# An audio tower on eight cores: ScalarE's activation tables loaded in other places

**Profile.** One profiled execution on the slowest core, in us unless ns is written; L12 is line 12 of the kernel. 1 busy time (PEld: TensorE's weight loads), 2 busy tenths in 40 slices (PEclk: granted clock), 3 DMA queues, 4 the chain that ended last, 5 costly groups with the idle time before them and its releaser, 6 DMA issues. The chain is left out here.

```text
span 1702.9 us, 30282 instructions; the slowest of 8 cores (1682.6 to 1702.9 us)
## 1 busy us (share of the span) xinstructions
PE 1475.4 (87%) x8111; PEld 1015.1 (60%) x8111; DVE 1033.0 (61%) x3391; ACT 690.5 (41%) x1329; POOL 387.7 (23%) x559
## 2 busy tenths in 40 slices
PE   7988999899996798987858989989998998777877
PEld 4656567675576555566644556556565566555755
DVE  5656743545346555434668978987986775443544
ACT  3244552226531155522424545544544553333132
POOL 2100001000011000000248755834844730000200
PEclk9998998999998899978979999999999999999889
DMA  6300000000001400000012212212131201000000
GB/s 174 91 1 1 1 1 1 1 1 1 1 1 43 150 2 2 1 1 1 1 25 65 81 65 70 85 59 65 36 114 36 48 20 58 13 13 13 1 1 3
DMA packets 28795, 57.36 MB, mean 34 GB/s; under 512 B 14648, under 2 KB 18488, under 8 KB 27096
## 3 DMA queue, kind: packets, MB, share of 16 engines
q1 hardware_dynamic: 13272, 42.94, 8.2%
q0 software_dynamic: 15360, 12.49, 3.2%
HBM read 50.36 MB, written 0.10 MB: 30 GB/s over the span
## 5 line engine op out<-in xcount | busy, mean ns | idle before, releaser
L469 PE MATMUL psum<-nothing_bf,ident_bf 124*124 124x248 bf16 x2324 | 305.9, 292 | 66.9 <-PEq L454 51.1
L469 PEld LDWEIGHTS psum<-nothing_bf,ident_bf 124*124 124x124 bf16 x2324 | 279.6, 149 | 86.1 <-issue 82.6
L2669 PE MATMUL psum<-hidden,tables 128*128 128x372 f32 x768 | 313.2, 492 | 16.4 <-issue 9.7
L2329 POOL DMA_INDIRECT gathered_rows<-in_rows,picked_keys x192 | 251.7, 1311 | 109.0 <-DVE weighed_rows L2339 53.1
L2679 ACT ACTIVATE hidden<-psum 128x372 f32<-128x372 f32 x384 | 181.7, 480 | 178.4 <-PE psum L2642 136.2
L2642 PE MATMUL psum<-score_parts,pair_of_keys 128*128 128x372 f32 x384 | 232.9, 609 | 7.0 <-PEq L454 7.0
L2722 DVE SCALAR_TENSOR_TENSOR hidden<-psum,hidden 128x372 f32<-128x372 f32 x384 | 204.0, 535 | 38.3 <-ACT hidden L2679 16.3
L2669 PEld LDWEIGHTS psum<-hidden,tables 128*128 128x128 f32 x768 | 128.1, 190 | 97.7 <-issue 72.0
L1038 POOL TENSOR_TENSOR probs_t_of_part<-probs_t_of_part,weights_shared 124x124 f32<-124x124 f32 x48 | 23.5, 494 | 383.0 <-ACT probs_t_of_part L964 366.8
L2642 PEld LDWEIGHTS psum<-score_parts,pair_of_keys 128*128 128x128 f32 x384 | 73.3, 192 | 52.3 <-issue 8.7
L463 ACT ACT_TABLE_LOAD x47 | 60.3, 1283 | 96.9 <-PEq L454 96.8
(11 more groups left out here) (579 smaller groups left out, 2572.8 us busy)
## 6 DMA issues: line engine op xcount, KB each, us to landing
tables<-in_tables SPq DMA_DIRECT2D x8, 2048.0 KB, 8.2
windows<-in_x SPq DMA_DIRECT2D x12, 504.0 KB
score_parts<-score_parts SPq DMA_DIRECT2D x48, 93.0 KB
gathered_rows<-in_rows,picked_keys POOLq DMA_INDIRECT x192
layer_weights<-in_layers SPq DMA_DIRECT2D x5, 480.0 KB, 3.8
tables<-in_pack_late SPq DMA_DIRECT2D x1, 1872.0 KB, 7.4
weights_own<-in_pack_own SPq DMA_DIRECT2D x1, 1718.0 KB, 11.2
expert_hidden<-in_mixture SPq DMA_DIRECT2D x1, 1152.0 KB, 13.0
```

The lines of the kernel that those rows point to most:

```text
L469: pe.matmul(self.bank(bank)[0:P, 0:2 * P], self.identb[:, :], self.still[:, :], start=True, stop=True)
L2329: pool.indirect_dma_start(row, None, self.dram["rows"], bass.IndirectOffsetOnAxis(ap=self.KEYS[:, i:i + 1], axis=0))\
L2669: pe.matmul(KV(u), self.TABLES[u // 2][:, 128 * c:128 * c + 128], PK(m), start=(c == 0), stop=(c == NC - 1)).then_inc(s["pv_ready"], 1)
```

**Starting point.**

- time, median of 3 runs: 1714.68 us (1698.62, 1714.68, 1721.97)
- time of the profiled execution: 1704.81 us
- its span, slowest core / fastest core: 1702.9 / 1682.6 us
- TensorE busy, share of the span: 1475.4 us, 87%
- VectorE: 1033.0 us, 61%
- ScalarE: 690.5 us, 41%, in 1329 instructions
- GpSimd: 387.7 us, 23%
- granted TensorE clock, mean of the slowest core: 0.941

**Task.**

```python
h = L0_tok(x)                       # softmax over a window of 9 tokens, scores with tanh
h = h + L0_attn(layernorm(h))       # relu attention
h = h + L0_ffn(layernorm(h))        # mixture of 8 experts and a shared one, exact gelu
h = h + L1_attn(layernorm(h))       # memory with phases (below)
h = h + L1_ffn(layernorm(h))        # experts of heads, gates by softmax
h = h + L2_attn(layernorm(h))       # plain softmax attention
h = h + L2_ffn(layernorm(h))        # product keys
h = h + L3_attn(layernorm(h))       # four inner layers (below)
h = h + L3_ffn(layernorm(h))        # attention, then a mixture of 8 experts with silu

# a mixture's routing
rw = softmax(x @ Wr); topw, topi = top_k(rw, 2); topw = topw / sum(topw)
# the memory
key_phase = tanh(tanh(x @ Wk1 + bk1) @ Wk2 + bk2) * PI      # query_phase likewise
mem_real = cumsum(cos(key_phase) * v); mem_imag = cumsum(sin(key_phase) * v)
gates = softmax(relu(x @ Wg1 + bg1) @ Wg2 + bg2)
# one inner layer
q = softmax(split(x @ Wq) * scale, axis=-1); k = softmax(split(x @ Wk) * scale, axis=-2)
x = x + einsum(q, einsum(k, v)) @ Wo + bo
x = x + gelu(layernorm(x) @ W1 + b1) @ W2 + b2
```

**Patch.**

`norm()` gets a parameter `then`: the table to load right behind the square root of its own block. Before, it did that only for jobs with Tanh, with Exp's table. `route()` gets one too, loaded behind the softmax's exponential. By these, the loads of Exp for the three routings, the four inner layers and the gates of the heads, of Gelu for the six mixtures that use it, and of Silu for the last one stand one block earlier. In the memory stage (which runs twice) the load of the sine table moves from ahead of the block's projections to behind their copies, ahead of the Abs; and Exp's table is loaded behind the last sine, and no longer in the block of the gate softmax. For the first routing it is loaded behind the sines of the phases. The last norm's Sqrt is loaded in the block ahead of it. The number of loads stays the same.

```diff
--- before.py
+++ after.py
@@ -479,7 +479,7 @@
     def norm(self, src, dst, groups, width, eps, center=True, gamma=None, beta=None, loads=None, turned=None, jobs=None, nt=None,
-             parts=None, behind=None):
+             parts=None, behind=None, then=None):
@@ -563,8 +563,8 @@
                 act.wait_ge(s["var_ready"], 1)
                 act.activation(stat, stat, ACT.Sqrt).then_inc(s["std_ready"], 1)
-                if any(ACT.Tanh in job for job in jobs or ()):
-                    self.tables(act, ACT.Exp)
+                if then is not None:
+                    self.tables(act, then)
                 if turned is not None:
@@ -1100,7 +1100,7 @@
             self.softmax_steps(block, x, groups, width, before, after)
-    def route(self, probs, eps):
+    def route(self, probs, eps, then):
@@ -1899,9 +1900,9 @@
         s, n = self.s, self.nt * P
         xs, gates = self.XS[:, :], self.GS[:, :]
-        self.norm(self.H, self.X, self.nt, D, 1e-5, parts=xs, jobs=[("t", self.wx("m0_r"), xs.bitcast(F32), self.RT, None)],
+        self.norm(self.H, self.X, self.nt, D, 1e-5, parts=xs, then=None if b == 0 else ACT.Exp, jobs=[("t", self.wx("m0_r"), xs.bitcast(F32), self.RT, None)],
                   behind=self.low_weights_and_sines if b == 0 else None)
-        self.route(self.RT, 0.0)
+        self.route(self.RT, 0.0, ACT.Gelu)
         w2 = self.w("m0_w2")
@@ -1967,6 +1968,7 @@
             act.wait_ge(s["phase_ready"], 1)
             act.activation(r[0:D, :], r[0:D, :], ACT.Sin, bias=self.w("half_pi")[0:D, :], scale=-1.0).then_inc(s["phase_ready"], 1)
+            self.tables(act, ACT.Exp)
@@ -1975,15 +1977,11 @@
         seq = lambda a: a.rearrange("p (q l) -> p q l", l=L)
         own = lambda a, j: a[:, L * j:L * j + L]
-        self.norm(self.H, self.X, self.nt, D, 1e-5, turned=self.XT,
+        self.norm(self.H, self.X, self.nt, D, 1e-5, turned=self.XT, then=ACT.Exp,
                   jobs=[("c", self.wx("h1_k1"), xt, self.C1, ACT.Tanh), ("c", self.wx("h1_q1"), xt, self.C2, ACT.Tanh)])
...
         MP, MV, MS = (self.PT[:, 2 * i:2 * i + 2, :].rearrange("p a l -> p (a l)") for i in range(3))
         with self.block() as block:
-
-            @block.scalar
-            def _(act):
-                self.tables(act, ACT.Sin)
@@ -2003,12 +2001,14 @@
                     act.wait_ge(s["out_done"], 1)
                     act.activation(self.OF[:, :], self.bank(6)[:, 0:D], ACT.Copy).then_inc(s["out_done"], 1)
+                self.tables(act, ACT.Sin)
                 for u in (k, q):
...
                     act.activation(u[0:D], u[0:D], ACT.Sin, bias=self.w("half_pi")[0:D, :], scale=-PI_DOWN).then_inc(s["phase_ready"], 1)
                     act.activation(u[D:128], u[D:128], ACT.Sin, scale=PI_DOWN).then_inc(s["phase_ready"], 1)
+                self.tables(act, ACT.Exp)
@@ -2165,7 +2165,7 @@
                     last = pe.matmul(second[:, n, :], self.C2[:, P * n:P * n + P], self.wx("f1_fc2"), start=True, stop=True)
                 last.then_inc(s["prod_ready"], 1)
-        self.norm(heads(self.A), heads(self.Y), NT * NH, HD, 1e-8, gamma=self.w("f1_fg"), beta=self.w("f1_fb"), turned=self.C1,
+        self.norm(heads(self.A), heads(self.Y), NT * NH, HD, 1e-8, gamma=self.w("f1_fg"), beta=self.w("f1_fb"), turned=self.C1, then=ACT.Exp,
                   jobs=[("t", self.wx("f1_fgate"), self.C1, self.GL2b, None)])
@@ -2779,7 +2779,7 @@
         xt = self.XT[:, 0:L]
         F = self.FW[i]
-        self.norm(self.R, self.X, NT, D, 1e-5,
+        self.norm(self.R, self.X, NT, D, 1e-5, then=ACT.Exp,
                   loads=(lambda sp: self.load_layer(sp, l + 1, 1 - i, s["loaded"]), 16), turned=self.XT,
@@ -2856,7 +2856,7 @@
                     last = pe.matmul(self.bank(5)[0:P, D * t:D * t + D], C1[0:D + 1, P * t:P * t + P], self.CW, start=True, stop=True)
                 last.then_inc(s["prod_ready"], 1)
-        self.norm(self.R, self.X, NT, D, 1e-5, turned=self.XT)
+        self.norm(self.R, self.X, NT, D, 1e-5, turned=self.XT, then=ACT.Gelu)
         self.mixture(self.R, self.XT, None, 128, lambda e, c: ([F[:, 192 + 128 * c:320 + 128 * c]],), None,
@@ -2953,16 +2953,17 @@
                 act.wait_ge(s["turned"], 1)
                 act.activation(self.C1[0:D, 0:LO], self.bank(0)[0:D, 0:LO], ACT.Copy).then_inc(s["copied_a"], 1)
+                self.tables(act, ACT.Sqrt)
...
                 dve.tensor_tensor(R, R, out, ALU.add).then_inc(s["step_dve"], 1)
         xs = self.XS[:, :]
-        self.norm(R, X, NO, D, 1e-6, center=False, gamma=self.w("f3_2"), parts=xs,
+        self.norm(R, X, NO, D, 1e-6, center=False, gamma=self.w("f3_2"), parts=xs, then=ACT.Exp,
                   jobs=[("t", self.wx("f3_r"), xs.bitcast(F32), self.RT[:, 0:NO], None)], nt=NO)
         RT = self.RT[:, 0:NO]
-        self.route(RT, 1e-9)
+        self.route(RT, 1e-9, ACT.Silu)
         w2, ch, wide = self.wx("f3_w2"), F3_WIDE // 2, E3 * F3_WIDE
```

**Forecast.** The kernel was taken as a row of short blocks with all engines meeting at each end, where only exposed table-load time costs. 1714.68 - 7.1 + 2.6 = 1710.2 us, taken as 1709.5, between 1699 and 1719.

**Outcome.** Run time stayed within half a per cent, up by 0.41%.

The changed kernel is 0.4% slower: 1711.31 us against 1710.02 us as the medians of 22 runs each. The ratio to the kernel before is 1.0041, with a 95% interval of 1.0022 to 1.0060, about 7 us. Some executions of either kernel ran in a slower state of the chip; the ratio compares the others, and so it is not the quotient of the two medians. The profiled execution after has a span of 1709.3 us.

The account below looks back on a forecast made before the run.

Parts of the forecast that it names:

- 7.1 us gained where loads left the block starts: Routings 2.0, gate softmaxes 2.2, inner mixtures 1.6, two large Gelu mixtures 0.4 each, last norm's Sqrt and Silu mixture 0.5 us.
- 2.6 us lost where the sine load came onto ScalarE's chain: Memory stage: the load between copies and Abs puts its full 1.28 us on the path, twice.
- VectorE's chain ends those blocks: Routing and gate softmax blocks: VectorE finishes last, so nearly all exposed load time (0.6 and 0.75 us) comes back.
- 4.2 us of gain in three routings and three gate softmaxes: Three routings at about 0.65 us each, 2.0 us; three gate softmaxes, two in the memory and one of the heads, 2.2.
- its strongest way to be wrong: Fixed-length TensorE fillers hold softmax blocks open; little of 7.1 us returns, sine loads cost 2.6: about 1717 us, no chance given.
- the 0.75 expected: Gate softmax: the load left 0.75 us exposed between the max's subtraction and the exponential, nearly all to be won.
- the estimate of 0.4 each: The two large Gelu mixtures: moving their table loads earlier was estimated to gain 0.4 us each.
- The inner layers were to win 1.6 us: Inner mixtures: TensorE waited 0.39 us for the first late Gelu; over four layers 1.6 us gained.
- The 0.5 us forecast for the last norm's square root and the Silu mixture: Last norm's Sqrt load and the Silu mixture's load, moved earlier: estimated gain 0.5 us together.

**Why the prediction had the sign wrong.**

The prediction took the time to fall by 0.3%, to 1709.5 us; the kernel became 0.4% slower. That the measured median, 1711.31 us, lies so near is luck: the forecast started from 1714.68 us, the median of three runs, where 22 runs of the same kernel gave 1710.02. (Its own sum gave 1710.2 us; the 0.7 us down to 1709.5 have no reason.) The forecast was two sums: 7.1 us gained where loads left the block starts, 2.6 us lost where the sine load came onto ScalarE's chain. Both sizes were wrong, in the same direction.

**The main cause is the sine load in the memory stage.** Moved alone, in the kernel before, it gave a ratio of 1.0039 (1.0010 to 1.0068); the whole change gave 1.0041 (1.0022 to 1.0060). With it alone moved, the two passes of the memory stage grew by 2.99 and 4.25 us, 7.24 together, as medians over the cores. On its own the ratio's interval would also allow a smaller loss; that the loss is this load's is read from the stages.

**The step that failed first: the cost of the sine load was counted as 2 x 1.28 us.** The mechanism was rightly seen: the load now stands ahead of the Abs, and VectorE waits for the last sine. The Abs came 1.42 and 1.40 us later behind the last copy, 2.82 together. The Trainium skill (ScalarE: Activation LUTs, section What ACT_TABLE_LOAD costs) gives about 1283 ns for the load, which the trace repeats on all 47, and a drain of about 1380 ns beside it; here the chain shifted by 1.41 us in all, so the drain is not seen in this place.

The missing 4.4 us (7.24 less 2.82) lie behind the last sine, in TensorE's work and its clock. The prediction ended its sum at the block's end and never asked what TensorE does there. TensorE is fed 12.6 us of filler matmuls in that block, a fixed number. When the block's end moved by 1.4 us, TensorE's idle time behind the filler grew from 1.37 to 2.80 us in the first pass and from 0.86 to 2.27 in the second. Behind that, the granted clock fell from 1.00 to 0.50, which is 1.2 GHz, earlier than before: on one core in the second pass it stayed down for about 10 us instead of about 3. The projection's last 24 matmuls, 2 columns wide, took 5.12 us instead of 2.75 on that core, and the causal product's first scores were copied 4.66 us behind the gate's logits in the second pass instead of 2.98, as medians over the cores.

The link from the idle stretch to the clock shows when all traces are put together: six kernels, eight cores and two passes each. Where TensorE had been idle for 2.27 to 2.81 us (the sine load behind the copies, the filler 12.6 us), the 24 narrow matmuls took 5.12 us, all at the lower clock, in 30 of 32 cases. Where it had been idle for 0.79 to 1.38 us, they did so in 22 of 64, eight of which are the first pass of the kernel before. So the early fall went with the longer idle stretch in nearly all cases, and a short one did not prevent it. With the filler lengthened to 14.1 us, and the load left in its bad place, 3.93 us came back of the 5.85 by which the whole change had lengthened the two memory stages. Part of that can be chance: with the sine load put back, the two stages took 76.90 and 75.89 us, and 74.67 and 74.27 in a kernel that differed from it only in the fillers of the routings. By the Trainium skill (TensorE: Matmul & The Clock Gate, Part 1: The HAM clock gate), the clock is set by how busy the array has lately been; with the longer filler the 24 matmuls ahead of the narrow ones took 2.78 us, their time at the full clock, on five of eight cores in the first pass, in agreement. The page also says that where the clock changes differs from run to run of one kernel, and the cores of one run differ likewise here: on the other three cores these matmuls took 3.43 to 3.62 us.

**The second step that failed: "VectorE's chain ends those blocks".** It was the reason for 4.2 us of gain in three routings and three gate softmaxes, and it held in two of the six. In the routings TensorE's fillers end last: on every core, before and after, VectorE was done with the gates before TensorE came to their transposes. These are the second routing's rows on one core before and one after, with the filler, VectorE's last step and the transposes:

```profile
369.28 8.47 PE L469 MATMUL psum<-nothing_bf,ident_bf 124*124 124x248 bf16 x65 [0.63 <-PEq L454]
376.99 0.43 DVE L1135 TENSOR_TENSOR gates_twice<-stat_of_part,row_sum_of_part 124x96 f32<-124x96 f32 x2
377.59 1.44 PE L1145 MATMUL psum<-weights_first,gates_twice 124*128 124x124 f32 x12
```

```profile
372.54 8.49 PE L469 MATMUL psum<-nothing_bf,ident_bf 124*124 124x248 bf16 x65 [0.64 <-PEq L454]
379.70 0.43 DVE L1135 TENSOR_TENSOR gates_twice<-stat_of_part,row_sum_of_part 124x96 f32<-124x96 f32 x2
380.87 1.43 PE L1145 MATMUL psum<-weights_first,gates_twice 124*128 124x124 f32 x12
```

VectorE was done 8.14 us after the filler's start before, and 7.59 after the change (376.99 + 0.43 - 369.28, 379.70 + 0.43 - 372.54). The transposes came at 8.31 and 8.33 us, behind the filler, both times. The gain of 0.55 us became waiting. It was the same in the last routing (transposes at 6.02 and 6.00 us) and in the gate softmax of the heads, whose fillers take 4.07 us of a block of 4.37 us both times. The forecast had this as its strongest way to be wrong, at 1717 us, which is all of the gain lost but still only 2.6 us for the sine loads, not 7.2. With the routings' fillers 0.75 us shorter, the stretch from the router's logits to the first Gelu did shrink, by 0.75 and 0.61 us as medians over the cores.

The whole sum of gains was too large. With the sine load put back alone, a gain of 7.1 us would be a ratio of 0.996; the measured 1.0015 (0.9982 to 1.0048) allows at most 3 us of gain.

**What was right.** The gate softmax of the memory, where VectorE does end the block, won 0.69 and 0.70 us of the 0.75 expected. At the start of the large mixtures 0.47 us were won (4.28 to 3.81 us from the copy of the gates to the first Gelu), of which about 0.1 was given back later in the mixture, so the estimate of 0.4 each is about right. In these blocks a load moved ahead did make the block faster, as forecast.

**What stays open.** The inner layers were to win 1.6 us. Where the mixtures of the first two inner layers ran undisturbed (the shortest over the cores) they went from 14.28 to 13.98 and from 14.65 to 14.36 us, 0.3 each. The medians of all four layers' stretches show no gain: together 136.18 us before and 137.05 after. But with only the sine load moved, and no load of the inner layers touched, the attention of the fourth layer also grew by 1.12 us, and the mixture of the first shrank by 1.71. Shifts of this kind are as large as what the change could bring there, so its value in these layers can't be read. The stretch of the product keys, in which no load moved, took 604.9 to 616.9 us over the cores before and 606.4 to 619.6 after; a spread like this is probably a good part of why the ratios have wide intervals. The 0.5 us forecast for the last norm's square root and the Silu mixture were not read apart. Nor is it shown why the clock fell earlier in the second memory stage when the sine load was back in its old place. And it was not isolated whether the other moves cost anything by themselves: the interval with the sine load put back allows a gain of 3 us and a loss of 8.

**What to carry to other kernels.**

A table load moved ahead is worth what sticks out past its block's first input, and only if that engine's chain, and not a filler of fixed length, ends the block; read both ends before a gain is counted. A load moved behind other work of its engine is no longer hidden if that engine is busy from there to the block's end. Where TensorE is kept awake by a fixed number of filler matmuls, every change of another engine's chain needs the filler set anew: here 1.4 us at a block's end came with more than that again, in these profiles, in the slower matmuls behind it.

**What the runs showed of the hardware that was not expected.**

TensorE's clock fell to 1.2 GHz behind idle stretches of only 1.37 us, followed by 24 matmuls of 64 columns and 24 of 2 columns: on core 1 before the change the granted clock was 1.00 from 254 to 256 us and 0.53 in the next 2 us, although TensorE is recorded busy throughout.

```profile
254.00:256.00 2.00, 1.97 (x19) 2.00 (x19) 0.00 (x0) 0.39 (x1) 0.00 (x0) 1.00 0.00 0
256.00:258.00 2.00, 2.00 (x12) 1.88 (x11) 0.56 (x1) 0.10 (x1) 0.00 (x0) 0.53 0.00 0
```

The same block behind the same idle stretch need not do this. Before the change, the 24 matmuls of 2 columns took 5.12 us on all eight cores in the first pass. With the sine load in its old place and only other loads and fillers changed, five cores took 5.12 us in one kernel and none in the other, where five took 2.75 or 2.76 us. Cores that run the same program differ too: before the change, the part from the first copy to that of the gate's logits took between 4.14 and 5.05 us in the first pass, and 2.69 to 2.94 us in the second.
